# Expert outputs joined to the residual by accumulating transfers of Pool, in a macaron block with two expert layers

## The edit

The loads of y into yin by SyncE and the sums of VectorE are gone. At the end of each expert layer Pool waits for the last scatters, as SyncE did, and then issues eight transfers from y straight to xres with an addition at the destination: first those of the first choice for batches 0 to 3, then those of the second choice, each of which waits until the first choice of its batch has landed, so that two additions to the same bytes are never under way together. VectorE waits for the semaphore of a batch where it added before; SyncE waits for it ahead of the stores.

```diff
-        s_yin = [[sem(f"s_yin{i}_{k}") for k in range(TOPK)] for i in range(2)]
-        s_x1 = sem("s_x1")
+        s_ysum = [sem(f"s_ysum{g}") for g in range(BATCH)]
...
 (SyncE)
-                for t in range(NTILE - STEP, NTILE):
-                    sp.wait_ge(s_ysent[t % STEP], 32 * (sent_before(f, t) + 1))
-                for g in range(BATCH):
-                    n = f * BATCH + g
-                    if n >= 2:
-
-                        sp.wait_ge(s_x1, n - 1)
-                    for k in range(TOPK):
-                        sp.dma_start(yin[:, n % 2, k, :, :],
-                                     y_dram[f].rearrange("(k b p t) d -> k b p t d", k=TOPK, b=BATCH, p=P)[k, g])\
-                            .then_inc(s_yin[n % 2][k], 16)
             for g in range(BATCH):
-                sp.wait_ge(s_x1, BATCH + g + 1)
+                sp.wait_ge(s_ysum[g], 16 * TOPK * 2)
                 sp.dma_start(out[g].rearrange("(p t) d -> p t d", p=P), xres[:, g, :, :]).then_inc(s_out, 16)
...
 (Pool)
                 expert_tiles(pool, f, tile, ROW_PEEL)
+                for t in range(NTILE - STEP, NTILE):
+                    pool.wait_ge(s_ysent[t % STEP], 32 * (sent_before(f, t) + 1))
+                for k in range(TOPK):
+                    for g in range(BATCH):
+                        if k > 0:
+                            pool.wait_ge(s_ysum[g], 16 * (TOPK * f + k))
+                        pool.dma_start(xres[:, g, :, :],
+                                       y_dram[f].rearrange("(k b p t) d -> k b p t d", k=TOPK, b=BATCH, p=P)[k, g],
+                                       accum_op=ALU.add).then_inc(s_ysum[g], 16)
...
 (VectorE)
-            def add_outputs(f, g):
-
-                n = f * BATCH + g
-                for k in range(TOPK):
-                    dve.wait_ge(s_yin[n % 2][k], 16 * (n // 2 + 1))
-                    ins = V.tensor_tensor(xres[:, g, :, :], xres[:, g, :, :], yin[:, n % 2, k, :, :], ALU.add)
-                    if k < TOPK - 1:
-                        link(ins)
-                ins.then_inc(s_x1, 1)
-                if f == 0:
-                    dve.wait_ge(s_x1, n + 1)
+            def await_sum(g):
+
+                dve.wait_ge(s_ysum[g], 16 * TOPK)
...
                     for g in range(2):
-                        add_outputs(0, g)
+                        await_sum(g)
                         statistics(number["lru", 0, g])
-                    add_outputs(0, 2)
+                    await_sum(2)
                     measure(number["lru", 0, 2])
                     recurrence(0)
...
                         if g == 0:
-                            add_outputs(0, 3)
+                            await_sum(3)
                             measure(number["lru", 0, 3])
...
                 expert_tiles(dve, f, tile)
-            for g in range(BATCH):
-                add_outputs(1, g)
```

## What the kernel has to compute

```python
x = x + 0.5 * ffn(layernorm(x), router_w, router_b, w1, b1, w2, b2)
x = x + attn(layernorm(x), nu_log, theta_log, B_re, B_im, C_re, C_im, D, gamma_log)
x = x + 0.5 * ffn(layernorm(x), router_w, router_b, w1, b1, w2, b2)

def ffn(x, ...):                       # x: 4 x 1024 x 128
    topk_val, topk_idx = top_k(x @ router_w.T + router_b, 2)
    weights = softmax(topk_val)
    outs = for each expert: (silu(h1) * h2) @ w2.T + b2,  h1, h2 = split(x @ w1.T + b1)
    return (outs[topk_idx] * weights).sum over the 2 choices
```

## The kernel as it stood

| | |
|---|---|
| time, median of 3 runs | 701.67 us (699.86 to 715.15) |
| the profiled execution: its own time, its span | 704.42 us, 702.6 us |
| granted TensorE clock, mean | 0.882 |
| busy: PE, DVE, ACT, POOL | 69%, 64%, 51%, 49% of the span |
| chain that ended last, by engine | PE 32%, DVE 31%, issue 13%, ACT 11% |
| all adds of y to xres on VectorE (L867) | 16, median 1224 ns |
| loads of y by SyncE (L349) | 16 of 512 KB, 4.6 us to landing |

### Profiler output for the unedited kernel

One profiled execution on the slowest core, in us unless ns is written; L12 is line 12 of the kernel. 1 busy time (PEld: TensorE's weight loads), 2 busy tenths in 40 slices (PEclk: granted clock), 3 DMA queues, 4 the chain that ended last, 5 costly groups with the idle time before them and its releaser, 6 DMA issues.

```text
span 702.6 us, 16502 instructions
## 1 busy us (share of the span) xinstructions
PE 481.5 (69%) x4576; PEld 414.5 (59%) x4577; DVE 452.9 (64%) x1337; ACT 357.5 (51%) x798; POOL 342.1 (49%) x463
## 2 busy tenths in 40 slices
PE   3523036687999999952988773028586999999930
PEld 2422015475888888852887772017374888888820
DVE  7891997344666666689799674255253666677625
ACT  4763224445777777742255322016353777777720
POOL 1476731667555555550002767403755555555540
PEclk9999997899999999975889775559797999999985
DMA  6042432333222222106000111102233222222118
GB/s 220 30 140 95 138 81 41 83 75 81 61 62 52 50 56 52 39 5 213 28 0 12 51 38 51 34 15 60 80 75 73 61 61 52 53 51 60 38 49 311
DMA packets 94522, 49.69 MB, mean 71 GB/s; under 512 B 81902, under 2 KB 84720, under 8 KB 94484
## 3 DMA queue, kind: packets, MB, share of 16 engines
q1 hardware_dynamic: 85396, 32.31, 18.9%
q0 software_dynamic: 9088, 16.94, 7.5%
HBM read 17.25 MB, written 23.24 MB: 58 GB/s over the span
## 4 chain that ended last, share of the span: by engine, by line
PE 32%; DVE 31%; issue 13%; ACT 11%; another core or an unknown queue 7%; DMA 3%; SPq 1%; POOL 1%; ACTq 0%; POOLq 0%; DVEq 0%
PE bank L1123 6%; PE bank L1124 6%; PE bank L1125 6%; PE bank L1141 4%; PE bank L1142 4%; PE bank L1140 4%; DVE act L942 4%; ACT acth L520 3%; ACT gate L512 3%; DVE bn L621 3%; DMA yin<-y 2%; DVE xres L867 2%; ACT xn L443 2%; ACT yout L530 2%
## 5 line engine op out<-in xcount | busy, mean ns | idle before, releaser
L406 POOL DMA_INDIRECT y<-yout,dest x156 | 178.3, 1143 | 171.1 <-ACT yout L530 146.2
L1123 PE MATMUL bank<-xt_t,w1h 128*128 128x256 f16 x624 | 176.2, 282 | 39.7 <-DMA xt_t<-rows 23.9
L385 POOL DMA_INDIRECT rows<-rows,slot_i x128 | 135.7, 1060 | 134.5 <-DVE slot_i L699 93.4
L942 DVE SCALAR_TENSOR_TENSOR act<-bank,bias,gate 128x256 f32<-128x256 f32 x312 | 139.7, 479 | 85.2 <-ACT gate L512 65.4
L1125 PE MATMUL bank<-xt_t,w1l 128*128 128x256 f16 x624 | 175.7, 282 | 4.0 <-issue 4.0
L1124 PE MATMUL bank<-xt_t,w1h 128*128 128x256 f16 x624 | 175.9, 282 | 1.0 <-issue 0.8
L948 DVE TENSOR_TENSOR actl<-act,acth 128x512 f16<-128x512 f32 x156 | 108.5, 696 | 75.4 <-ACT acth L520 56.5
L512 ACT ACTIVATE gate<-bank,bias 128x256 f32<-128x256 f32 x312 | 131.8, 477 | 45.0 <-PE bank L1125 22.7
L520 ACT CAST acth<-act 128x512 f16<-128x512 f32 x156 | 96.3, 618 | 89.4 <-issue 48.6
L1140 PE MATMUL bank<-w2h,acth 128*128 x624 | 125.9, 224 | 6.7 <-issue 6.7
L1142 PE MATMUL bank<-w2h,actl 128*128 x624 | 124.6, 221 | 7.1 <-issue 7.1
(11 more groups left out here) (201 smaller groups left out, 558.6 us busy)
## 6 DMA issues: line engine op xcount, KB each, us to landing
yin<-y SPq DMA_DIRECT2D x16, 512.0 KB, 4.6
wst<-in_w_t SPq DMA_DIRECT2D x8, 512.0 KB
y<-yout,dest POOLq DMA_INDIRECT x156
rows<-padrow SPq DMA_DIRECT2D x18, 130.0 KB
xres<-in_x SPq DMA_DIRECT2D x8, 256.0 KB, 3.7
wst<-in_w_t SPq DMA_DIRECT2D x8, 256.0 KB
rows<-rows,slot_i POOLq DMA_INDIRECT x128
out<-xres SPq DMA_DIRECT2D x4, 512.0 KB, 6.9
```

Of the source, the lines that this page charges most:

```text
L385: pool.indirect_dma_start(out=rows_dram[f], out_offset=bass.IndirectOffsetOnAxis(ap=slot_i[:, k, f, g, t:t + 1], axis=0), in_=rows[:, k, g ...
L406: pool.indirect_dma_start(out=y_dram[f], out_offset=bass.IndirectOffsetOnAxis(ap=dest[:, t % STEP, r:r + 1], axis=0), in_=yout[:, t % STEP ...
L942: V.scalar_tensor_tensor(act[:, j, :], up_ps[j][:, SLOT:], bias[:, t % STEP, HB + j:HB + j + 1], gate[:, j, :], ALU.add, ALU.mult).then_in ...
L1123: T.matmul(o, w1h[:, bass.ds(at, P)], xt_t[:, t % STEP, 0, :], start=True, stop=False)
```

## A guess before measuring

VectorE was taken to bound the middle, the transfers and last store the end. +1.5 us and +8 us made about +9 us on 701.7, that is 710 us, 8 times in 10 between 695 and 725.

## On the chip

Slower: a run takes 3.0% more time than it did.

| | before | after |
|---|---|---|
| time, median of 10 runs, same chip | 699.84 us | 721.10 us |
| ratio, 95% interval | | 1.0298 (1.0261 to 1.0336): 20.8 us slower |
| profiled execution: its own time, its span | 704.42 us, 702.6 us | 714.58 us, 712.8 us |
| granted TensorE clock, mean share of full speed | 0.882 | 0.874 |

The kernel became slower by 3.0%. Ratios compare undisturbed runs only, so they are not always the quotients of the medians.

A forecast was written before the change was run, and what follows sets the result against it.

The forecast's parts named there:

- the rate: Both stretches where expert outputs join the residual: eight accumulating transfers take twice the plain loads' 12.1 us, 24 us, 3 us each.
- the tail: End of the kernel: last sum there at 706.5 us, then 4.1 us for the store, end at 710.6 against 702.6: +8 us.
- the middle: After the first expert layer: batch 0 9 us late, 7.4 us of VectorE's sums given back, together +1.5 us.
- The late start of the middle: After the first expert layer: the sum of batch 0 comes at 332 us against 323.3 before, 9 us late.
- what the sums taken from VectorE give back: After the first expert layer: the removed sums of batches 1 to 3, 3 x 2.48 = 7.4 us, are all gained.
- strongest way to a faster kernel: Both stretches: accumulation costs no rate, eight transfers end in 12 us, 693 us; chance of over 2% faster 0.03.

## Review

### Why the prediction was right about the rate and the tail, and wrong about the middle

The prediction had a slowdown of some 9 us (710 us); 20.8 us were measured. The main cause is the rate: the transfers that add at their destination moved their bytes at about half the rate of those that overwrite. With the addition, the eight transfers of an expert layer took 22.1 us of all 16 DMA engines; the same transfers from the same queue without it took 11.6 us. On one chip the kernel took 728.4 us with the addition and 710.8 us without it, and without it it was as fast as the kernel before (ratio 1.0023, 0.9978 to 1.0067).

- **The rate was right.** The prediction doubled the 12.1 us of the plain loads, because the destination must be read too, and had 24 us; 22.1 us were measured. The Trainium skill, page "Collectives: The Full Stack", section "The bandwidth ceiling: the fold count and why AG ≠ RS ≠ AR", says of collectives among four ranks that ReduceScatter, where the transfer engines add, has half the rate of AllGather, where they copy, because the addition needs two source reads and not because of the addition itself, and gives a measured ratio of 1.93. The transfers here are no collectives, but the traces agree in size, 22.1 / 11.6 = 1.9; that the reads are the reason is not shown by any run here.

- **The tail was right.** It had +8 us, as 24 us of transfers and 4.1 us for the last store (681.3 + 1 + 24 is 706.3 and not 706.5, a slip that weighs nothing). The stretch from the last scatter to the end went from 23.6 to 32.5 us, +9.0 us, and with the tail changed alone it was 32.5 us too, with a ratio of 1.0150 (1.0083 to 1.0218), some 11 us. With transfers that overwrite it was 23.3 us.

- **The late start of the middle was right.** The sum of batch 0 was to come 9 us late; it came 8.6 us late.

- **The step that failed is what the sums taken from VectorE give back.** All six sums of batches 1 to 3, 7.4 us, were counted as gained, as if VectorE alone bounded the stretch, so that the middle was to cost only 1.5 us. Some 2.6 us came back. The recurrence of batch 0 needs matrix products that hang on the sum of batch 0 by way of the statistics, the normalisation and the transposes. From the first statistics to the recurrence it took 17.25 us before (323.29 to 340.54) and 15.7 us after (335.07 to 350.77): 1.55 us came back of the 4.95 us of the four sums of batches 1 and 2, which stood ahead of the recurrence of batch 0, and VectorE then waited 3.5 us for the products. Of the 2.48 us of batch 3's two sums 1.1 us came back (24.7 us before and 23.6 us after from the recurrence of batch 1 to that of batch 2). So of the 8.6 us by which batch 0 was late 6.0 us were left at the recurrence of batch 2. For batch 0 this could be read from the trace before: the products ended at 339.54, 1 us ahead of the recurrence. Once the sums were out of the way, this second chain, hidden until then, was the bound. With the middle changed alone the kernel was slower by a ratio of 1.0091 (1.0051 to 1.0131), some 6.5 us, in place of the 1.5 us of the prediction. When only the order of the transfers was changed, so that batch 0 was complete 4.7 us sooner and batch 1 with it, 5.6 us of these went away (ratio 1.0012, 0.9976 to 1.0048; 4.2 us between the medians), which shows that the landing of the first batches sets this stretch.

- **The rest is open.** The two halves, changed one at a time, make some 17 us together, the stretches of the traces 9 + 6 = 15 us (the middle up to the second expert layer took 163 us in the mean of two traces with VectorE's sums and 169.5 us in the mean of four with accumulating transfers). The first comparison measured 20.8 us (2.6 to 3.4%), a second one of the same two kernels 2.75% with an interval from 1.7 to 3.8%. Some 4 to 6 us of the first are not located. No run shows whether they belong to the addition at all. Single traces differ as much in stretches that the change does not touch: from the recurrence of batch 2 to the second expert layer it took 89.2 us before, 85.0 us in the first trace of the changed kernel and 89.1 us in the second. VectorE waits there in one piece, for 14.5, 11.2 and 19.2 us in these three traces, on something that the trace does not name. So the first trace of the changed kernel shows only 1.8 us more up to the second expert layer, of the 6.0 us that were lost.

The prediction's strongest way to a faster kernel, accumulation at the full rate with 693 us, needed both the rate and the full give-back. The kernel with overwriting transfers had the rate, and was not faster than before: the sum of batch 0 came 3.3 us late and its recurrence 3.1 us late, behind the products.

### What to carry to other kernels

Work that a transfer takes over is not free: price a transfer that adds at twice the time of a plain one (1.9 times here), and ask whether the first consumer waits for the first or for the last of the batch. When work is taken from the busiest engine of a stretch, look in the trace of before how much sooner the next chain ends than the busiest engine; here it was 1 us, and of four sums of 4.95 us only 1.55 us came back. Where several transfers share a queue, the order of issue decides who starts first: with both transfers of batches 0 and 1 issued ahead of those of batches 2 and 3, the loss in the middle went from a ratio of 1.0091 to 1.0012.

### What the runs showed of the hardware

An accumulating transfer of 512 KB also cost Pool more to issue: 0.83 to 0.86 us for each second choice, against 0.53 us when it overwrites.

The sixteen products of batch 0 that its recurrence needs took 5.1 to 6.8 us in all traces, and the same sixteen of batch 1 3.62 us. The windows of the kernel after show the clock with it (us; PE, PEld, DVE, ACT, POOL busy; granted clock; DMA share; GB/s):

```profile
320.00:335.00 15.00, 2.20 (x14) 2.01 (x12) 3.73 (x17) 0.58 (x1) 6.44 (x8) 0.61 0.98 185
335.00:350.00 15.00, 6.98 (x22) 5.39 (x23) 11.19 (x76) 7.38 (x18) 0.00 (x0) 0.54 0.48 96
350.00:365.00 15.00, 14.41 (x110) 13.68 (x109) 10.36 (x39) 1.07 (x2) 0.00 (x0) 1.00 0.00 1
```

PE was busy for 2.2 of 15 us while the sums were awaited; the products of batch 0 (345.25 to 350.66) ran in the stretch with a mean granted clock of 0.54, near the lower of the two levels (1.2 GHz), and those of batch 1 at 1.00. So the chain behind the late sum ran at a low clock just when it was the bound. The change did not bring this: in the kernel before the same products took 6.08 us, and in the one after 5.41 us.
